# Attention scores, transposed: from one matmul on the full array to two accumulated matmuls in one 64-row half, heads alternating between the halves

**Trace summary.** One profiled execution on the slowest core, in us unless ns is written; L12 is line 12 of the kernel. 1 busy time (PEld: TensorE's weight loads), 2 busy tenths in 40 slices (PEclk: granted clock), 3 DMA queues, 4 the chain that ended last, 5 costly groups with the idle time before them and its releaser, 6 DMA issues. The chain is left out here.

```text
span 1111.2 us, 16494 instructions
## 1 busy us (share of the span) xinstructions
PE 909.6 (82%) x5190; PEld 286.3 (26%) x5190; DVE 817.3 (74%) x1314; ACT 685.8 (62%) x1416; POOL 557.3 (50%) x729
## 2 busy tenths in 40 slices
PE   5557999999999999999999999999987543644565
PEld 3311222222222222222222222222221322433332
DVE  5787888889889988988998898898851351222157
ACT  5714777777787777778777777877876301232213
POOL 6780020124356555635645563574567666266635
PEclk9967999999999999999999999999999666668889
DMA  5893332011342221223222222000132000620097
GB/s 139 259 252 69 105 95 62 16 37 43 75 124 86 89 94 41 54 57 93 83 85 88 53 59 48 7 7 14 47 115 87 9 2 3 179 70 21 20 401 280
DMA packets 110717, 96.35 MB, mean 87 GB/s; under 512 B 51486, under 2 KB 86592, under 8 KB 109222
## 3 DMA queue, kind: packets, MB, share of 16 engines
q1 hardware_dynamic: 93382, 88.12, 26.6%
q0 software_dynamic: 14336, 4.25, 1.8%
q10 hardware_dynamic: 2912, 2.93, 1.3%
HBM read 49.36 MB, written 65.24 MB: 103 GB/s over the span
## 5 line engine op out<-in xcount | busy, mean ns | idle before, releaser
L318 DVE TENSOR_REDUCE half_max<-s_pair 128x2 f32<-128x1024 f32 x512 | 601.8, 1217 | 78.1 <-PE s_pair L307 74.6
L1472 ACT ACTIVATE probs<-st_bank 128x512 f32<-128x512 f32 x1024 | 544.0, 603 | 171.8 <-PE st_bank L1568 159.0
L1334 POOL DMA_INDIRECT table<-rows,keys_i x256 | 255.4, 998 | 181.7 <-PE pv_bank L1577 68.9
L1568 PE MATMUL st_bank<-q_stack,k_stacks 98*128 98x512 bf16 (+1 forms) x1024 | 324.5, 388 | 13.7 <-ACT probs L1472 5.4
L1577 PE MATMUL pv_bank<-probs,values 128*9 128x512 f32 x2048 | 268.5, 596 | 3.1 <-ACT unit_out L1407 2.8
L307 PE MATMUL s_pair<-k_stacks,q_stack 64*128 64x512 bf16 x1024 | 202.5, 395 | 28.4 <-DVE half_max L318 26.0
L307 PEld LDWEIGHTS s_pair<-k_stacks,q_stack 64*128 64x128 bf16 x1024 | 49.3, 93 | 344.0 <-issue 197.5
L1568 PEld LDWEIGHTS st_bank<-q_stack,k_stacks 98*128 98x128 bf16 (+1 forms) x1024 | 77.7, 97 | 173.4 <-issue 85.8
L1786 POOL DMA_INDIRECT results<-out,ids x64 | 62.2, 972 | 51.4 <-ACT out L1848 32.7
L1223 POOL CAST shift<-minus_max 128x16 bf16<-128x16 f32 x32 | 6.5, 202 | 101.6 <-DVE minus_max L324 101.5
L1819 DVE TENSOR_TENSOR h<-s_pair,gsig 128x256 f32<-128x256 f32 x16 | 6.8, 425 | 65.0 <-issue 36.3
(11 more groups left out here) (270 smaller groups left out, 882.2 us busy)
## 6 DMA issues: line engine op xcount, KB each, us to landing
results<-zeros SPq DMA_DIRECT2D x8, 2048.0 KB
table<-blank SPq DMA_DIRECT2D x8, 772.0 KB, 6.3
probs<-table SPq DMA_DIRECT2D x16, 386.0 KB
q_stack<-q_image SPq DMA_DIRECT2D x96, 64.0 KB
k_stacks<-k_image SPq DMA_DIRECT2D x96, 64.0 KB
k_image<-k_piece SPq DMA_DIRECT2D x16, 256.0 KB, 3.3
table<-rows,keys_i POOLq DMA_INDIRECT x256
k_stacks<-results SPq DMA_DIRECT2D x2, 2048.0 KB, 17.2
```

Source lines behind the costliest of these rows:

```text
L318: nc.vector.tensor_reduce(halves[:, h:HG:SIDE_HEADS, tile, half], stacks.s_pair[slot % S_SLOTS][:].rearrange("p (s k) -> p s k", s=SIDES), ...
L1334: pool.indirect_dma_start(out=table, out_offset=bass.IndirectOffsetOnAxis(ap=keys_i[c % 2][:, pick:pick + 1], axis=0), in_=rows[c % 2][:, ...
L1472: A.activation(probs[:, s % P_SLOTS, :], st_bank[at % ST_BANKS][:], ACT.Exp).then_inc(bank_free, 1)
L1568: M(bank(at)[:], k_stack[g][own, tile // PER, h, tile % PER * P:(tile % PER + 1) * P], q_stack[g][own, half, h, :], start=True, stop=True) ...
```

**Timings so far.**

- median of 3 runs: 1089.45 us (1088.73 to 1093.62)
- the profiled execution's span: 1111.2 us
- TensorE busy: 909.6 us (82%)
- VectorE busy: 817.3 us (74%)
- ScalarE busy: 685.8 us (62%)
- GpSimd busy: 557.3 us (50%)
- in 420 to 540 us: TensorE, VectorE, ScalarE busy: 115.61, 107.85, 92.73 of 120 us
- granted TensorE clock in 420 to 540 us: 1.00
- transposed scores started in 200 to 300 us: 134

**Computes.**

```python
scores = jnp.einsum('bhqd,bhkd->bhqk', q, k) * scale
rel_bias = rel_pe @ w_rel
idx = jnp.arange(t)[:, None] - jnp.arange(t)[None, :] + (t - 1)
bias = jnp.transpose(rel_bias[idx], (2, 0, 1))[None]
attn = jax.nn.softmax(scores + bias, axis=-1)
out = jnp.einsum('bhqk,bhkd->bhqd', attn, v)
...
return _moe_forward(hidden_states, ...)
```

**Change tried.** Before, a head's main and rest rows lay in one column of the stack, below each other (side 0: main in rows 0 to 63, rest from 64; side 1 the other way round, with 32 filled rows between), and `scores_t` was one matmul over 98 or 128 rows. Now both planes of a head lie in the same 64-row half, in different columns, and `scores_t` makes two matmuls into one bank: 64 main rows, which start the sum, and 34 rest rows, which end it. Heads are taken in the order 0, 2, 1, 3, so that the half changes with every step, and `times_values` takes its probabilities in that order. The filled rows and their memsets go.

```diff
-MAIN_AT = (0, HALF_ROWS)
-REST_AT = (HALF_ROWS, 0)
-SHIFT_AT = tuple(r + 2 * REST_ROWS for r in REST_AT)
-STACK_ROWS = (SHIFT_AT[0] + SHIFT_ROWS, P)
-GAP_AT = SHIFT_AT[1]
+SIDE_AT = (0, HALF_ROWS)
+SHIFT_AT = tuple(r + 2 * REST_ROWS for r in SIDE_AT)
+REST_HALF_ROWS = 2 * REST_ROWS + SHIFT_ROWS
+MAIN_PLANE, REST_PLANE = 0, 1
+HEAD_OF = (0, 2, 1, 3)
+def in_plane(plane):
+    return slice(SIDE_HEADS * plane, SIDE_HEADS * (plane + 1))
...
 def K_PLACED(side, bias=False):
-    main, rest = MAIN_AT[side] + bias * MAIN_ROWS, REST_AT[side] + bias * REST_ROWS
-    return (main, slice(0, 2)), (main + 2 * HD, slice(1, 3)), (rest, slice(2, 4))
+    main, rest = SIDE_AT[side] + bias * MAIN_ROWS, SIDE_AT[side] + bias * REST_ROWS
+    return (MAIN_PLANE, main, slice(0, 2)), (MAIN_PLANE, main + 2 * HD, slice(1, 3)), (REST_PLANE, rest, slice(2, 4))
...
-                G.memset(stacks.k[g][SHIFT_AT[0]:SHIFT_AT[0] + SHIFT_ROWS, :, 0:SIDE_HEADS, :], 1.0).then_inc(stacks.ones_done, 1)
-                pool.wait_ge(stacks.ones_done, g + 1)
-                for v, (stack, value) in enumerate(((stacks.k[g], 1.0), (stacks.q[g], 0.0))):
-                    G.memset(stack[GAP_AT:GAP_AT + P // 4, :, SIDE_HEADS:HG, :], value).then_inc(stacks.gaps_done, 1)
-                    pool.wait_ge(stacks.gaps_done, 2 * g + v + 1)
+                for side in range(SIDES):
+                    G.memset(stacks.k[g][SHIFT_AT[side]:SHIFT_AT[side] + SHIFT_ROWS, :, in_plane(REST_PLANE), :], 1.0).then_inc(stacks.ones_done, 1)
+                    pool.wait_ge(stacks.ones_done, SIDES * g + side + 1)
...
             def scores_t(s):
                 n, j = s // STEPS, s % STEPS
                 _, half, g = unit_of(n)
-                tile, h = j // HG, j % HG
-                own = slice(0, STACK_ROWS[h // SIDE_HEADS])
+                tile, side, h = j // HG, HEAD_OF[j % HG] // SIDE_HEADS, HEAD_OF[j % HG] % SIDE_HEADS
                 if j == 0:
                     pe.wait_ge(shift_in, (n + 1) * PUT)
                 at = place["step", s]
-                M(bank(at)[:], k_stack[g][own, tile // PER, h, tile % PER * P:(tile % PER + 1) * P],
-                  q_stack[g][own, half, h, :], start=True, stop=True).then_inc(bank_ready, 1)
+                to = bank(at)
+                for plane, rows in ((MAIN_PLANE, HALF_ROWS), (REST_PLANE, REST_HALF_ROWS)):
+                    own, column = slice(SIDE_AT[side], SIDE_AT[side] + rows), SIDE_HEADS * plane + h
+                    mm = M(to[:], k_stack[g][own, tile // PER, column, tile % PER * P:(tile % PER + 1) * P],
+                           q_stack[g][own, half, column, :], start=(plane == MAIN_PLANE), stop=(plane == REST_PLANE))
+                mm.then_inc(bank_ready, 1)
...
                     mm = M(pv_bank[PART * h:PART * h + VW, :], values[:, n % GROUPS, tile, VW * h:VW * (h + 1)],
-                           probs[:, (s + h) % P_SLOTS, :], start=(tile == 0), stop=(tile == TILES_T - 1),
+                           probs[:, (s + HEAD_OF.index(h)) % P_SLOTS, :], start=(tile == 0), stop=(tile == TILES_T - 1),
                            tile_position=(0, PART * h))
```

More of the change, by code:

```diff
@@ L56 @@
 HALF_ROWS = 2 * MAIN_ROWS
-MAIN_AT = (0, HALF_ROWS)
-REST_AT = (HALF_ROWS, 0)
-SHIFT_AT = tuple(r + 2 * REST_ROWS for r in REST_AT)
-STACK_ROWS = (SHIFT_AT[0] + SHIFT_ROWS, P)
-GAP_AT = SHIFT_AT[1]
+SIDE_AT = (0, HALF_ROWS)
[3 more added lines that the diff above has]
+HEAD_OF = (0, 2, 1, 3)
 Q_PLACE = (1, 2, 0)
 K_PLACES = 4
+def in_plane(plane):
+    return slice(SIDE_HEADS * plane, SIDE_HEADS * (plane + 1))
 def Q_PLACED(side, bias=False):
-    main, rest = MAIN_AT[side] + bias * MAIN_ROWS, REST_AT[side] + bias * REST_ROWS
-    return (main, slice(1, 3)), (main + 2 * HD, slice(1, 3)), (rest, slice(0, 2))
+    main, rest = SIDE_AT[side] + bias * MAIN_ROWS, SIDE_AT[side] + bias * REST_ROWS
+    return (MAIN_PLANE, main, slice(1, 3)), (MAIN_PLANE, main + 2 * HD, slice(1, 3)), (REST_PLANE, rest, slice(0, 2))
 def K_PLACED(side, bias=False):
-    main, rest = MAIN_AT[side] + bias * MAIN_ROWS, REST_AT[side] + bias * REST_ROWS
-    return (main, slice(0, 2)), (main + 2 * HD, slice(1, 3)), (rest, slice(2, 4))
+    main, rest = SIDE_AT[side] + bias * MAIN_ROWS, SIDE_AT[side] + bias * REST_ROWS
+    return (MAIN_PLANE, main, slice(0, 2)), (MAIN_PLANE, main + 2 * HD, slice(1, 3)), (REST_PLANE, rest, slice(2, 4))
 def wait_apart(engine, registers, met, *waits):
@@ L216, in __init__ @@
         sem = lambda name: ctx.enter_context(nc.semaphore(name))
-        self.q = [sb(f"q_stack{g}", [P, 2, HG, CHUNK], BF16) for g in range(GROUPS)]
-        self.k_all = sb("k_stacks", [P, GROUPS, 2, HG, CHUNK], BF16)
+        self.q = [sb(f"q_stack{g}", [P, 2, 2 * SIDE_HEADS, CHUNK], BF16) for g in range(GROUPS)]
+        self.k_all = sb("k_stacks", [P, GROUPS, 2, 2 * SIDE_HEADS, CHUNK], BF16)
         self.k = [self.k_all[:, g] for g in range(GROUPS)]
@@ L233, in __init__ @@
         self.s_ready, self.max_done, self.row_max_done = sem("s_ready"), sem("max_done"), sem("row_max_done")
-        self.gaps_done, self.ones_done = sem("gaps_done"), sem("ones_done")
+        self.ones_done = sem("ones_done")
         self.no_rows_done, self.ident16_done = sem("no_rows_done"), sem("ident16_done")
@@ L240, in load_side @@
     chunks = slice(2 * b, 2 * b + 2)
-    mine = slice(SIDE_HEADS * side, SIDE_HEADS * (side + 1))
     heads = slice(HG * g + SIDE_HEADS * side, HG * g + SIDE_HEADS * (side + 1))
     for stack, image, placed in ((stacks.q[g], q_image, Q_PLACED), (stacks.k[g], k_image, K_PLACED)):
-        for r, places in placed(side):
-            engine.dma_start(stack[r:r + 2 * HD, :, mine, :].rearrange("r c h i -> r c (h i)"),
+        for plane, r, places in placed(side):
+            engine.dma_start(stack[r:r + 2 * HD, :, in_plane(plane), :].rearrange("r c h i -> r c (h i)"),
                              image[chunks, places, :, heads, :].rearrange("c u d h i -> (u d) c (h i)")).then_inc(stacks.loaded[g], 16)
@@ L259, with plane_of @@
 LOAD = 16 * (6 * SIDES + 1)
-def side_of(stack, row, rows, side):
-    return stack[row:row + rows, :, SIDE_HEADS * side:SIDE_HEADS * (side + 1), :].rearrange("r c h i -> r c (h i)")
+def plane_of(stack, row, rows, plane):
+    return stack[row:row + rows, :, in_plane(plane), :].rearrange("r c h i -> r c (h i)")
 def load_bias_queries(engine, stacks, bias_q_image, g, side):
     heads = slice(HG * g + SIDE_HEADS * side, HG * g + SIDE_HEADS * (side + 1))
-    for r, places in Q_PLACED(side, bias=True):
-        engine.dma_start(side_of(stacks.q[g], r, 2 * HD, side),
+    for plane, r, places in Q_PLACED(side, bias=True):
+        engine.dma_start(plane_of(stacks.q[g], r, 2 * HD, plane),
                          bias_q_image[:, places, :, heads, :].rearrange("c u e h i -> (u e) c (h i)")).then_inc(stacks.bias_rows_in[g], 16)
 def load_bias_keys(engine, stacks, bias_k_image, side):
-    for r, places in K_PLACED(side, bias=True):
+    for plane, r, places in K_PLACED(side, bias=True):
         for c in range(2):
-            engine.dma_start(stacks.k[0][r:r + 2 * HD, c, SIDE_HEADS * side:SIDE_HEADS * (side + 1), :],
+            engine.dma_start(stacks.k[0][r:r + 2 * HD, c, in_plane(plane), :],
                              bias_k_image[c, places].rearrange("u e (o i) -> (u e) o i", o=1).to_broadcast([2 * HD, SIDE_HEADS, CHUNK])).then_inc(stacks.bias_rows_in[0], 16)
 def copy_bias_keys(engine, stacks, g, side):
-    for r, rows in ((MAIN_AT[side] + MAIN_ROWS, MAIN_ROWS), (REST_AT[side] + REST_ROWS, REST_ROWS)):
-        engine.dma_start(side_of(stacks.k[g], r, rows, side), side_of(stacks.k[0], r, rows, side)).then_inc(stacks.bias_rows_in[g], 16)
+    for plane, r, rows in ((MAIN_PLANE, SIDE_AT[side] + MAIN_ROWS, MAIN_ROWS), (REST_PLANE, SIDE_AT[side] + REST_ROWS, REST_ROWS)):
+        engine.dma_start(plane_of(stacks.k[g], r, rows, plane), plane_of(stacks.k[0], r, rows, plane)).then_inc(stacks.bias_rows_in[g], 16)
 LOAD_BIAS = (16 * 9 * SIDES,) + (16 * 5 * SIDES,) * (GROUPS - 1)
@@ L305, in row_scores @@
     for side in range(SIDES):
-        own, head = slice(MAIN_AT[side], MAIN_AT[side] + HALF_ROWS), SIDE_HEADS * side + h
+        own, head = slice(SIDE_AT[side], SIDE_AT[side] + HALF_ROWS), SIDE_HEADS * MAIN_PLANE + h
         mm = nc.tensor.matmul(stacks.s_pair[slot % S_SLOTS][:, side * CHUNK:(side + 1) * CHUNK],
@@ L836, in put_shift @@
                     r, first = SHIFT_AT[side] + p, (p * SIDES + side) * SIDE_HEADS * PER
-                    sp.dma_start(q_stack[g][r:r + 1, half, SIDE_HEADS * side:SIDE_HEADS * (side + 1)].rearrange("o h i -> o (h i)"),
+                    sp.dma_start(q_stack[g][r:r + 1, half, in_plane(REST_PLANE)].rearrange("o h i -> o (h i)"),
                                  shiftT[first:first + SIDE_HEADS * PER, :]).then_inc(shift_in, 16)
@@ L1643, in _ @@
                 row_scores(pe, nc, stacks, slot)
-            pe.wait_ge(stacks.ones_done, GROUPS)
```

(2 more changed lines are left out.)

**Effect.** The edit cost 6.2% of the run time.

The changed kernel took 1158.55 us (median of 4 runs, 1157.72 to 1158.79) against 1090.35 us: slower, 1.0617 times the kernel before (95% interval 1.0597 to 1.0637), or 68 us. The profiled execution took 1158.53 us, its span is 1156.7 us. The traced execution of the kernel before is some 20 us longer than its timed runs, but behind the attention: from the start of the last product with the values it takes 260.5 us (850.69 to 1111.2), the changed kernel 240.0 us (916.69 to 1156.7). The rounds of the attention can therefore be compared. The granted TensorE clock from 420 to 540 us is 1.00 in both.

The account below looks back on a forecast made before the run. TensorE and VectorE were taken to hold each other: TensorE gains 0.12 us a round, VectorE lets a third through, 0.04 us x 256 rounds, some 10 us less, so 1080 us, between 1060 and 1135 us.

Parts of the forecast that it names:

- The skew of 0.21 us a round: TensorE's scores: one head's rest plane runs beside the next head's main plane, adding only 0.21 us a round.
- The price of changing between half and full array: TensorE: some 0.11 us more per change, five times a round; three changes fall away, taking off 0.33 us.
- TensorE's chain: TensorE issues a round in 2.74 us; less 0.33 us, plus 0.21 us, it gains 0.12 us a round.
- VectorE's load: VectorE needs about 2.68 us a round, so only a third of TensorE's gain comes through: 0.04 us a round.
- The other side: TensorE: halves do not overlap between steps, round 3.25 us against 2.98, 1159 us; chance of slower 0.35.

**Why the prediction was wrong.**

**The main cause.** The change made the kernel 68 us slower (1158.55 against 1090.35 us) by lengthening a chain that goes through ScalarE and the three score banks, not by giving TensorE more to do than it can. In every round of four steps TensorE can't start the fourth score before the exponential of the first one has freed its bank. The second matmul of a step adds 0.22 us until the first score is complete, and so until its exponential can start. 0.10 us of that is won back, as the first score now follows the row scores without a change of the array's division (0.23 us from start to start instead of 0.32), so that the exponential starts 0.86 us after the row scores instead of 0.75. The fourth step's second matmul adds another 0.23 us, from its start to the product with the values (0.54 us instead of 0.31). Hardly any of this was slack before: the fourth score started 0.06 us after the first exponential's end, and in the changed kernel, where it waits for that end, 0.05 us after it. 0.11 + 0.23 - 0.01 makes 0.33 us; the undisturbed round, from product to product, went from 2.70 to 3.02 us. In the average round, disturbed ones included, 0.25 us is left (from 2.99 to 3.23 us), and times 256 rounds that is 64 of the 68 us. Shown by: the added matmul left out of the first step alone gave back 44 us, out of the second step alone nothing (1158.50 us), out of the first and the fourth the whole loss (1081.85 us); and with all matmuls kept, exponentials that take 383 ns instead of 604 gave 1110.90 us, and the product with the values moved ahead of the fourth step, which takes the row scores out of the loop, 1112.56 us.

**What was right.** Two matmuls in different 64-row halves do run side by side, also across steps: the main planes of two steps started together and their rest planes together, two steps in 0.44 us (0.22 us a matmul, where the prediction read 0.21). The skew of 0.21 us a round that the prediction allowed for did not show there. The price of changing between half and full array, some 0.10 us on each change, was read nearly correctly (as 0.11 us) and fell away: the row scores and the first two steps together went from 0.86 to 0.67 us. The page "TensorEngine Tiling (Array Packing)" of the Trainium skill, section "Key Properties", says that switching the tiling mode drains the array while tiles of one mode work independently; the starts in the trace agree, with 0.32 us from start to start across a change and 0.22 us within one mode.

**The step that failed** is the one from TensorE's issue times to the kernel's time. The prediction took TensorE's chain as a sum of issue times, found it shorter by 0.12 us a round, and let VectorE's load decide how much of it comes through (10 us, 1080 us forecast). It never asked when the first score of a round becomes readable, nor who frees the fourth score's bank. The trace of the kernel before had it: ScalarE's first exponential started 0.75 us after the row scores and took 0.60 us, so that it ended at 1.35 us, and the fourth step used its bank at 1.41 us. A chain with about 0.01 us to spare was given 0.11 us more ahead of the exponential and 0.23 us more behind the fourth step's start. Nor did VectorE set the pace: it waited 92.5 us of 600 for TensorE's row scores, against 51.9 before. The gain in issue time went into waiting: the third and the fourth step, which could have run in 0.44 us as the first two do, were torn apart, with starts 0.62 us from each other.

**The other side.** The prediction named a way to be slower, that the halves would not overlap between steps, and priced it at 1159 us. That is the measured time, but not the mechanism: the halves do overlap, and leaving the added matmul out of each round's second step, 256 in all, changed nothing (1158.50 us). The price was also worked out unevenly: it set a lengthened undisturbed round (2.74 + 0.84 - 0.33 = 3.25 us) against an average one (2.98 us). Against the same 2.74 us the added 0.51 us would have made an estimate of 131 us in 256 rounds, not 69. That 0.27 us there and 0.25 us in the runs are nearly the same size is luck. A time that agrees does not confirm its reason.

**Where it hid in the page.** TensorE's busy share stayed at its ceiling in both kernels (115.61 and 116.21 of 120 us in the same stretch), since the modelled end of a matmul covers part of the wait behind it: in the changed kernel a rest plane of 0.38 us started at 446.36, and the next matmul, held up by the bank, at 446.77, of which 0.03 us show as idle. VectorE's 90% busy share before looked like the limit, but it fell to 83% (99.84 of 120 us) after the change: it was waiting in the same loop as the others.

**What to carry to other kernels.**

When one instruction is split into two that accumulate into the same buffer, add the second one's time to the latency of whoever reads the buffer, at every place where a ring of buffers closes a loop back to the producer; here the overlap of the two halves did not make up for it. Before pricing throughput, write down the loop "first write, reader's time, buffer free, next write" in start times from the timeline and see how much slack it has. If a loop is tight, look for work in it that need not stand there, and reorder: here the product with the values, issued one step earlier, left the row scores out of the loop, and that alone gave back 46 of the 68 us. Look for the wait again afterwards: in that kernel it had moved to the third step, which started 0.05 us after the exponential that freed its bank.

**What was not expected of the hardware.**

A matmul of one half started ahead of one issued earlier for the other half. In program order a step's main plane is followed by its own rest plane and only then by the next step's main plane; by the trace the two main planes started within 0.01 us of each other (both at 445.49), and the rest planes 0.22 us later (both at 445.71). I had expected the second step to start beside the first one's rest plane, one matmul later. The page "TensorE: Matmul & The Clock Gate" of the Trainium skill, section "Part 3: Packing small matmuls — row/col tiling", has matmuls start and end strictly in program order; the recorded starts here differ from that, and the next row scores bear them out: both of their matmuls, one in each half, started at 445.93, 0.22 us after the rest planes. With the second step one matmul later its half would have come free 0.22 us after the other.
